# Own taps read by a sigmoid straight from PSUM, and the small operations of the scales regrouped, in a fused GroupNorm and dynamic depthwise convolution

### What is the reference?

```python
# x: (16, 32, 128, 128) float32
z   = group_norm(x, G=32, eps=1e-5)              # one group per channel: per image and channel
avg = z.mean(axis=(2, 3))
dyn = avg @ w1.T + b1                            # w1: (32*9, 32)
wk  = sigmoid(dyn).reshape(b * c, 1, 3, 3)       # a 3x3 kernel per image and channel
y   = depthwise_conv(z, wk, padding=1) + conv_bias
out = x + (z - y) * fscale * z + y
```

### What was edited?

Three things. The own slot's taps: four input rows join the three of the bias, so that the matrix product of `dyn` itself adds -1e30 to the values of the other slots; the sigmoid reads all 288 values from PSUM and gives 0 there; a fifth column of `sig`, filled once, holds the minus one of the centre tap, and one sum over five on VectorE gives what the mask, the sum and GpSimd's subtraction gave. The scales: gain and offset are rewritten over paired tiles, so that seven operations become four, with the bias terms prepared once at the start (`fill_sides`). The epsilon: added by ScalarE as it copies the variance out of PSUM. Some places in the programs of TensorE and ScalarE move by one group or less.

```diff
@@ constants, lay_out_weights @@
+    spread[:, BIASES:] = own & ((parity == 0) & (row == TAPS))[:, None]
-    put("phase", row[:, None] == phase[None, :])
-    put("own", own.astype(np.float32))
+    put("phase", np.where(row[:, None] < TAPS, row[:, None] == phase[None, :], (row[:, None] == TAPS) & same))
...
+    other = np.broadcast_to(NEVER * (1 - np.eye(SLOTS, dtype=np.float32))[:, None, :], (SLOTS, GROUPS * SETS, SLOTS))
+    wr = np.concatenate([wr.reshape(TAPS * C, -1), br.reshape(TAPS, -1), other.reshape(SLOTS, -1)]).astype(np.float32)
@@ TensorE: chain @@
-                    late = 3 if j == 2 else 0
-                    if at == 8 + late:
+                    if at == (11 if j == 2 else 9):
                         mean_even(j)
-                    if at == 9 + late:
+                    if at == (12 if j == 2 else 10):
                         mean_odd(j)
-                    if at == 12 + late:
+                    if at == (15 if j == 2 else 13):
                         spread_even(j)
-                    if at == 13 + late:
+                    if at == 14 and j > 2:
                         spread_odd(j)
@@ VectorE @@
             def own_taps(j):
-                dve.wait_ge(dyn_done, 2 * j + 1)
-                nc.vector.tensor_tensor(own_dyn[:], dyn_ps[:, 0:GROUPS * SETS * SLOTS].rearrange("p (a c) -> p a c", c=SLOTS),
-                                        const_of("own").unsqueeze(1).to_broadcast([PARTS, GROUPS * SETS, SLOTS]),
-                                        ALU.mult).then_inc(own_dyn_ready, 1)
-                dve.wait_ge(own_dyn_ready, j + 1)
-                nc.vector.tensor_reduce(dyn[:], own_dyn[:], AX_X, ALU.add).then_inc(dyn_ready, 1)
+                dve.wait_ge(sig_ready, j + 1)
+                nc.vector.tensor_reduce(less_one[:], sig[:], AX_X, ALU.add).then_inc(less_one_ready, 1)
...
+            nc.vector.tensor_copy(sig[:, :, SLOTS], const_of("centre")).then_inc(centres_filled, 1)
@@ ScalarE @@
             def copy_stats(j):
                 act.wait_ge(zstats_done, 2 * j + 1)
-                nc.scalar.activation(zstats[:].rearrange("p a g -> p (a g)"), zstats_ps, ACT.Identity).then_inc(zstats_copied, 1)
+                nc.scalar.activation(numbers[:, j % 2, VAR], zstats_ps[:, GROUPS:], ACT.Identity,
+                                     bias=eps[:, 0:1]).then_inc(zstats_copied, 1)
+                nc.scalar.activation(dev_mean[:], zstats_ps[:, 0:GROUPS], ACT.Identity).then_inc(zstats_copied, 1)
...
             def sigmoid(j):
-                act.wait_ge(dyn_ready, j + 1)
-                nc.scalar.activation(sig[:], dyn[:], ACT.Sigmoid).then_inc(sig_ready, 1)
+                act.wait_ge(dyn_done, 2 * j + 1)
+                at_least(act, less_one_ready, j)
+                nc.scalar.activation(sig[:, :, 0:SLOTS], dyn_ps[:, 0:GROUPS * SETS * SLOTS].rearrange("p (a c) -> p a c", c=SLOTS),
+                                     ACT.Sigmoid).then_inc(sig_ready, 1)
...
-                    if nxt and g == (4 if i < 2 else 2):
+                    if nxt and g == (4 if i < 2 else 3):
                         copy_averages(i + 1)
-                    if stats and g == (5 if i == 0 else 3):
+                    if stats and g == (5 if i == 0 else 4):
                         count(i + 2)
...
-                    if i < 2 and g == 7:
+                    if i < 2 and g == 6:
                         sigmoid(i + 1)
@@ GpSimd @@
+            def fill_sides():
+                nc.gpsimd.tensor_tensor(neg_fcb[:], neg_f, gates[:, 1], ALU.mult).then_inc(factors_ready, 1)
+                for k in range(2):
+                    nc.gpsimd.tensor_copy(numbers[:, k, CB], gates[:, 1]).then_inc(sides_filled, 1)
+                pool.wait_ge(factors_ready, 1)
+                nc.gpsimd.tensor_tensor(factors[:, 1], neg_fcb[:], ones[:, 0:GROUPS], ALU.add).then_inc(sides_filled, 1)
+                pool.wait_ge(sides_filled, 3)
+
             def deviation(j):
-                n = numbers[:, j % 2]
-                pool.wait_ge(zstats_copied, j + 1)
-                nc.gpsimd.tensor_tensor(n[:, VAR], zstats[:, 1], eps[:], ALU.add).then_inc(var_ready, 1)
-                pool.wait_ge(var_ready, j + 1)
-                nc.gpsimd.tensor_tensor(n[:, R], n[:, VAR], minus_half[:], ALU.pow).then_inc(r_ready, 1)
+                pool.wait_ge(zstats_copied, 2 * (j + 1))
+                nc.gpsimd.tensor_tensor(inv_std[:, j % 2], numbers[:, j % 2, VAR], minus_half[:], ALU.pow).then_inc(r_ready, 1)
...
             def scales(j):
                 n = numbers[:, j % 2]
-                nc.gpsimd.tensor_tensor(n[:, G1], neg_f[:], n[:, R], ALU.mult).then_inc(g1_ready, 1)
-                nc.gpsimd.tensor_tensor(one_more[:], n[:, R], ones[:, 0:GROUPS], ALU.add).then_inc(bias_ready, 1)
-                nc.gpsimd.tensor_tensor(offset[:, j % 2], gates[:, 1], neg_mean[:, j % 2], ALU.subtract).then_inc(gain_ready, 1)
+                r = inv_std[:, j % 2].unsqueeze(1).to_broadcast([PARTS, 2, GROUPS])
+                nc.gpsimd.tensor_tensor(n[:, G1:GP + 1], factors[:], r, ALU.mult).then_inc(g1_ready, 1)
                 pool.wait_ge(g1_ready, j + 1)
-
-                nc.gpsimd.tensor_tensor(roots[:], n[:, VAR:G1 + 1], n[:, R].unsqueeze(1).to_broadcast([PARTS, 2, GROUPS]),
-                                        ALU.mult).then_inc(roots_ready, 1)
-                nc.gpsimd.tensor_tensor(bias_part[:], n[:, G1], gates[:, 1], ALU.mult).then_inc(bias_ready, 1)
+                nc.gpsimd.tensor_tensor(roots[:], n[:, VAR:G1 + 1], r, ALU.mult).then_inc(roots_ready, 1)
+                nc.gpsimd.tensor_tensor(slope[:, j % 2], n[:, GP:CB + 1], shift[:, j % 2], ALU.subtract).then_inc(gain_ready, 1)
                 pool.wait_ge(roots_ready, j + 1)
                 nc.gpsimd.tensor_tensor(beta[:, j % 2], roots[:, 0], inv_neg_f[:], ALU.mult).then_inc(beta_ready, 1)
-                pool.wait_ge(bias_ready, 2 * (j + 1))
-                nc.gpsimd.tensor_tensor(gain[:, j % 2], bias_part[:], one_more[:], ALU.add).then_inc(gain_ready, 1)
 
             def scaled_taps(j):
-                pool.wait_ge(sig_ready, j + 1)
-                nc.gpsimd.tensor_tensor(less_one[:], sig[:], const_of("centre"), ALU.add).then_inc(less_one_ready, 1)
                 pool.wait_ge(less_one_ready, j + 1)
```

More of the change, by code:

```diff
@@ L50 @@
 PAIRS = GROUPS // PAIR
-INPUTS = TAPS * C + TAPS
+BIASES = TAPS * C + TAPS
+INPUTS = BIASES + SLOTS
+NEVER = -1e30
 _AT = {}
@@ L55 @@
 for _name, _width in (("average", PARTS), ("band", HALF), ("centre", GROUPS * SETS),
-                      ("spread", INPUTS), ("phase", PARTS), ("own", SLOTS), ("counts", 1)):
+                      ("spread", INPUTS), ("phase", PARTS), ("counts", 1)):
     _AT[_name] = (_N, _N + _width)
@@ L120, in lay_out_weights @@
                 br[ph, :, k, q, :] = b[:, :, kh, TAPS - 1 - k].transpose(1, 0)
-    wr = np.concatenate([wr.reshape(TAPS * C, -1), br.reshape(TAPS, -1)])
+    other = np.broadcast_to(NEVER * (1 - np.eye(SLOTS, dtype=np.float32))[:, None, :], (SLOTS, GROUPS * SETS, SLOTS))
+    wr = np.concatenate([wr.reshape(TAPS * C, -1), br.reshape(TAPS, -1), other.reshape(SLOTS, -1)]).astype(np.float32)
     gate = np.stack([fscale.reshape(SLOTS, GROUPS)[slot], conv_bias.reshape(SLOTS, GROUPS)[slot]], axis=1)
@@ L177, in build @@
         neg_fs = sb("neg_fs", [PARTS, GROUPS])
-        neg_f = sb("neg_f", [PARTS, GROUPS])
+        neg_fcb = sb("neg_fcb", [PARTS, GROUPS])
         inv_neg_f = sb("inv_neg_f", [PARTS, GROUPS])
@@ L192, in build, with neg_mean_of @@
         row_stats = sb("row_stats", [PARTS, 2, GROUPS, 2])
-        neg_mean = sb("neg_mean", [PARTS, 2, GROUPS])
+        shift = sb("shift", [PARTS, 2, 2, GROUPS])
         moments = sb("moments", [PARTS, 2, GROUPS])
         square = sb("square", [PARTS, GROUPS])
-        zstats = sb("zstats", [PARTS, 2, GROUPS])
-        numbers = sb("numbers", [PARTS, 2, 3, GROUPS])
-        VAR, G1, R = range(3)
+        dev_mean = sb("dev_mean", [PARTS, GROUPS])
+        factors = sb("factors", [PARTS, 2, GROUPS])
+        numbers = sb("numbers", [PARTS, 2, 4, GROUPS])
+        VAR, G1, GP, CB = range(4)
+        inv_std = sb("inv_std", [PARTS, 2, GROUPS])
         roots = sb("roots", [PARTS, 2, GROUPS])
         beta = sb("beta", [PARTS, 2, GROUPS])
[L202 to L205, removed]
+        slope = sb("slope", [PARTS, 2, 2, GROUPS])
+        neg_f = factors[:, 0]
+        def neg_mean_of(j):
+            return shift[:, j % 2, 1]
         avg = sb("avg", [PARTS, GROUPS])
@@ L208, in build @@
         avg_rows = sb("avg_rows", [INPUTS, PARTS])
-        own_dyn = sb("own_dyn", [PARTS, GROUPS * SETS, SLOTS])
-        dyn = sb("dyn", [PARTS, GROUPS * SETS])
-        sig = sb("sig", [PARTS, GROUPS * SETS])
+        sig = sb("sig", [PARTS, GROUPS * SETS, SLOTS + 1])
         less_one = sb("less_one", [PARTS, GROUPS * SETS])
@@ L248, in build @@
         zstats_copied = sem("zstats_copied")
-        var_ready = sem("var_ready")
```

(36 more changed lines are left out.)

### What did one profiled run look like?

One profiled execution on the slowest core, in us unless ns is written; L12 is line 12 of the kernel. 1 busy time (PEld: TensorE's weight loads), 2 busy tenths in 40 slices (PEclk: granted clock), 3 DMA queues, 4 the chain that ended last, 5 costly groups with the idle time before them and its releaser, 6 DMA issues.

```text
span 289.8 us, 9057 instructions
## 1 busy us (share of the span) xinstructions
PE 236.8 (82%) x3506; PEld 171.0 (59%) x3506; DVE 244.8 (84%) x584; ACT 208.9 (72%) x370; POOL 242.0 (84%) x333
## 2 busy tenths in 40 slices
PE   0089957797888888989797988888888979799891
PEld 0056835565666565667575766656566757577560
DVE  2878684976999999999999999999999999755655
ACT  2248675474797978787878878796978787987820
POOL 0242838839989999999999999999999999999983
PEclk9999995997999999999999999999999999999997
DMA  7999503484594959597896969595959743444456
GB/s 271 413 420 422 208 3 164 159 341 166 185 428 177 367 235 369 241 349 316 284 380 224 415 202 404 224 376 236 360 228 367 300 165 163 166 165 166 165 244 244
DMA packets 10376, 77.62 MB, mean 268 GB/s; under 512 B 1275, under 2 KB 1502, under 8 KB 2654
## 3 DMA queue, kind: packets, MB, share of 16 engines
q1 hardware_dynamic: 10334, 77.06, 67.8%
HBM read 39.30 MB, written 37.75 MB: 266 GB/s over the span
## 4 chain that ended last, share of the span: by engine, by line
POOL 43%; PE 28%; DVE 11%; issue 10%; ACT 4%; DMA 3%; SPq 0%; POOLq 0%; DVEq 0%; ACTq 0%
POOL outs L837 29%; PE conv_ps L422 18%; POOL numbers L787 5%; PE conv_ps L428 5%; DVE outs L577 4%; DVE pieces L520 3%; DMA xs<-x 3%; ACT linear L708 2%; POOL less_one L825 1%; DVE row_stats L527 1%; ACT xs L687 1%; POOL moments L797 1%; PE dyn_ps L408 1%; POOL moments L792 1%; POOL square L795 1%
## 5 line engine op out<-in xcount | busy, mean ns | idle before, releaser
L422 PE MATMUL conv_ps<-xs,taps 64*64 64x448 f32 x1536 | 223.8, 556 | 5.5 <-DVE taps L551 2.7
L837 POOL TENSOR_TENSOR outs<-outs,linear 128x1152 f32<-128x1152 f32 x63 | 166.0, 2643 | 4.1 <-DVE outs L577 3.9
L422 PEld LDWEIGHTS conv_ps<-xs,taps 64*64 64x64 f32 x1536 | 109.3, 136 | 40.2 <-issue 23.6
L577 DVE SCALAR_TENSOR_TENSOR outs<-xs,beta,conv_ps 128x576 f32<-128x576 f32 x128 | 102.8, 804 | 32.6 <-PE conv_ps L422 32.5
L428 PE MATMUL conv_ps<-xs,taps 64*64 64x128 f32 x1536 | 116.7, 278 | 0.0
L708 ACT ACTIVATE linear<-xs,offset,gain 128x576 f32<-128x576 f32 x128 | 109.0, 855 | 1.8 <-POOL outs L837 1.8
L520 DVE BATCH_NORM_STATS2 pieces<-xs 128x6 f32<-128x64 f32 (+1 forms) x256 | 102.3, 448 | 5.5 <-DMA xs<-x 5.5
L687 ACT ACTIVATE xs<-xs,neg_mean 128x594 f32<-128x594 f32 x128 | 99.1, 777 | 0.0
L428 PEld LDWEIGHTS conv_ps<-xs,taps 64*64 64x64 f32 x1536 | 93.8, 136 | 2.6 <-issue 1.9
L544 DVE TENSOR_TENSOR taps<-dyn_ps,tap 128x1512 f32<-128x1512 f32 (+1 forms) x19 | 27.8, 1476 | 0.7 <-POOL tap L828 0.7
L787 POOL TENSOR_TENSOR numbers<-numbers,minus_half 128x8 f32<-128x8 f32 x16 | 26.4, 1648 | 1.3
(11 more groups left out here) (59 smaller groups left out, 161.5 us busy)
## 6 DMA issues: line engine op xcount, KB each, us to landing
xs<-x SPq DMA_DIRECT2D x30, 1188.0 KB, 11.2
out<-outs SPq DMA_DIRECT2D x30, 1152.0 KB, 5.2
xs<-x SPq DMA_DIRECT2D x4, 594.0 KB, 6.0
out<-outs SPq DMA_DIRECT2D x3, 576.0 KB, 2.8
out<-outs SPq DMA_DIRECT2D x2, 288.0 KB, 2.6
cst<-const SPq DMA_DIRECT2D x1, 248.0 KB, 7.7
w1s<-w1r SPq DMA_DIRECT2D x1, 111.4 KB
gates<-gate SPq DMA_DIRECT2D x1, 8.0 KB
```

Of the source, the lines that this page charges most:

```text
L422: return nc.tensor.matmul(tile(i, g, taken)[:, START:BANK], taps[given, i % 2, at:at + HALF], xs[given, i % XBUFS, g, 0:PAIRED, 1 + shift: ...
L577: nc.vector.scalar_tensor_tensor(out=outs[:, i % OBUFS, g].rearrange("p (k w) -> p k w", w=COLS), in0=xs[:, i % XBUFS, g, :, 1:1 + COLS], ...
L837: nc.gpsimd.tensor_tensor(tile, tile, linear[:, PAIR * k:PAIR * (k + 1)].rearrange("p g n -> p (g n)"), ALU.add).then_inc(out_ready, 1)
```

### How fast was the old version?

| | |
|---|---|
| median of 3 runs | 290.19 us (290.15 to 291.61) |
| the profiled execution | 291.86 us, span 289.8 us |
| TensorE busy | 236.8 us, 82% |
| VectorE busy | 244.8 us, 84% |
| ScalarE busy | 208.9 us, 72% |
| GpSimd busy | 242.0 us, 84% |
| granted TensorE clock, mean | 0.976 |
| HBM traffic over the span | 266 GB/s |

### Did it help?

Run time went down by 3.4%.

The kernel with the change takes 281.16 us (median of 4 runs, 279.26 to 283.81) beside 290.23 us (median of 4) for the kernel before; the ratio is 0.9655, 95% interval 0.9557 to 0.9753. The ratios in this document compare the mean times of those runs of each kernel that lie within 1.5% of its fastest, so the run at 283.81 us is not in this one. The interval is wide because the runs of the new kernel differ, and the mean granted clock of TensorE differs with them: 0.995 in the two at 279.3 us, 0.976 and 0.977 in the two at 283.0 and 283.8 us. The profiled execution took 283.00 us at 0.976. The profiled execution before took 291.86 us at the same 0.976, so the two traces compare like with like. In both the granted clock is 1.00 from 90 to 260 us; the lower values lie between 40 and 80 us, in the start, and in the last slice.

What follows compares the result with a forecast made beforehand. The prediction took GpSimd to bound the kernel from the third image on, VectorE close behind. Going from 15.61 to about 15.0 us per image over some 12 images saves 7 us, giving 283.2 us, range 279.5 to 288.5.

Steps and rivals of the forecast that it cites:

- The period per image: Steady images: the limit passes from GpSimd to VectorE and GpSimd together, at about 15.0 us per image instead of 15.61.
- GpSimd bounds the kernel, and the 0.95 us per image taken from it are all on the path: From the third image on, GpSimd sets 15.61 us per image; its cut of 0.95 us brings it to 14.66 us.
- close behind: VectorE per image before the change: 14.9 us busy, with waits for convolution tiles of 0.23 and 0.39 us.
- The sigmoid: ScalarE reaches the sigmoid about 1 us earlier than at 171.2, so VectorE's sum of taps should find it done.
- The rival: Late sigmoid on ScalarE: VectorE stands 0.6 us or more per image, kernel takes 293 us; chance of slower 0.06.
- its own terms: GpSimd per image: minus-one 0.40 us and epsilon 0.24 us removed; scales from 1.14 us to 0.8 us.
- VectorE's busy time per image: VectorE loses the 0.45 us mask, its sum grows about 0.1 us: 14.6 us busy, some wait for tiles remaining.
- The sum over the images: Over some 12 images, going from 15.61 to about 15.0 us each saves 7 us.
- the start and the end: The first two images and the end, which TensorE sets, give or take under 1 us.

### Why the prediction had the time and not the mechanism

The forecast was 283.2 us (279.5 to 288.5), and the kernel took 281.16 us, 0.9655 of before. The period per image, forecast at 15.0 us, was measured at 15.12 us; before the change it was 15.64 us. The reason given for the step from one to the other does not hold. That the total came out near is in part luck, as the last point shows.

- **"GpSimd bounds the kernel, and the 0.95 us per image taken from it are all on the path": this step failed.** With that cut alone the period stayed at 15.62 us. GpSimd was full, but so were two others at the same 15.6 us. One was VectorE: it was called close behind, with 14.9 us of work per image, but it worked 15.0 us and waited 0.62 us for convolution tiles. These waits were read as room and were none; they are 0.22 and 0.39 us in the changed kernel too. The profile's chain of waits, which ran over GpSimd without a break, shows one full engine and not that others are as full. The other was TensorE's stop, told below. GpSimd is a limit all the same: with 1.04 us of idle work put back on GpSimd alone, the changed kernel went back to 15.61 us and to 0.9994 of the time before. The cut is needed and is not enough. The Trainium skill, "Perfetto Trace Analysis", "Identifying the Most-Contended Engine", calls the engine with the highest occupancy the most contended (for TensorE and DMA it goes by other measures) and says to optimize it first. By it GpSimd comes first here, with 38.83 us busy in 40 against VectorE's 38.06; optimizing it by itself gave nothing in the steady part.

- **The main cause of the steady gain, 5.2 of the 8.6 us between the spans, is that four things went together; any one of them left in place gives up most or all of it.** (1) GpSimd's 1.0 us per image. (2) VectorE's mask. (3) TensorE's stop at the mean. (4) The sigmoid's place on ScalarE. In the changed kernel, (1) put back alone gave a period of 15.61 us, (3) alone 15.63 us, (4) alone 15.62 us; in the kernel before it was 15.64 us. The first three held the kernel before. The fourth held nothing there, as the sigmoid came behind VectorE's sum; it would have become a limit with the change itself, since the sum now waits for the sigmoid. For (2) no run put the mask alone back. An idle product on VectorE that moved its sum by 1.13 us made an image 1.14 us longer, so VectorE is what is left at 15.12 us, and by this estimate the mask's 0.42 us would take it to about 15.5. With all four gone the period is 15.12 us. VectorE's mask and sum went from 0.86 to 0.44 us, and these 0.42 us are most of the 0.52 us by which the image got shorter.

- **TensorE's stop was missing from the prediction.** In the kernel before, TensorE stood 0.88 us at the product of the mean until VectorE had the row statistics, and the next convolution tile stood behind it. That tile and the close of the one before it led to VectorE's fourth product, which began 2.20 us after the end of the row statistics. On VectorE's own side there were 2.20 us of work between the two: a product, the mask, the sum, a group's statistics. So there were two ways of equal length. Cutting the mask alone turned 0.45 us of work into a wait of 0.42 us, and cutting GpSimd's work as well left that wait and the period as they were. With the mean half a group later, TensorE does the first half of the next tile before it asks, finds the statistics there, and the fourth product comes 1.76 us after them (166.92 to 168.68). The trace before showed the stop (0.88 us at the mean, and 0.78 us at the second moments). The Trainium skill, "PSUM — Partial Sum Buffer", "Engine vs sequencer instructions", states that matmuls start and complete in program order. The trace agrees: from 169.62 to 170.50 us no matmul started, although the tile behind the mean needed nothing of it and its place in PSUM had been free since 169.11.

- **The sigmoid: right, and more was at stake than was said.** The prediction held that the sum, which now waits for the sigmoid, would find it done, because the count was moved one group later on ScalarE. It ends 1 us before the sum. With ScalarE's places put back alone, VectorE stood 0.41 us per image at the sum and the period was 15.62 us. The rival, that a late sigmoid would make the kernel slower than before, did not come true even there: that kernel lost the steady gain, at 0.9904 of before, and no more.

- **The sizes.** GpSimd's cut was put at 0.95 us, though its own terms (0.40, 0.24, and 1.14 less 0.8) add up to 0.98. Counted from start to start it is 1.05 us: 0.43 for the minus one, 0.29 for the epsilon, and 0.33 for the scales, whose four operations, put at 0.8 us, take 0.81 where an addition follows at once. VectorE's busy time per image was put at 14.6 us; with the 0.61 us of waits the period of 15.12 us leaves 14.51.

- **The sum over the images was right by two misses that cancel.** The forecast was 7 us for some 12 images at about 0.6 us each, and under 1 us for the start and the end. From image 3's banded matrices to image 15's there are 12 periods, and they got 7.6 us shorter. But ten of them gained 0.52 us each, 5.2 us. The last two, in which VectorE has few or no statistics left, gained 2.4 us, from 30.38 to 28.01 us. There GpSimd's cut does pay by itself: alone, in the kernel before, it took them to 29.04 us, and with the idle work put back they took 31.23 us. The start won 1.0 us, within what starts differ by, and the end nothing.

- **The total time of a variant does not tell its period.** With GpSimd's and VectorE's cuts and the old places, the period was 15.65 us, as before, and the kernel still took 0.9788 of the time before. In its trace the last two periods are 1.8 us shorter, and image 3's matrices come 4.5 us earlier. What moves the start by so much was not tried and stays open.

### What carries over to other kernels?

When an engine is full and has no idle time, check whether others have the same period before counting a cut on it: an engine without idle time is a limit, not the only one, and in a balanced kernel several coincide (here three at 15.6 us, and a fourth that the change would have brought). Count an engine's steady waits for tiles with its work until a run shows that they shrink. A cut in one limit then shows up as a new wait on the same engine, of about the size of the cut (0.42 us on VectorE, 0.87 us on GpSimd), and following that wait back is the way to the next thing to move. Putting idle work back into the changed kernel tells a limit from a follower, where cutting in the old kernel cannot. Look above all for small matmuls in TensorE's program that wait for another engine's result: half a group later cost nothing here, and without it the steady gain was gone.

### What did the runs show of the hardware that was not expected?

- A sigmoid of 288 elements per partition straight from PSUM takes 0.39 us on ScalarE, and one of 72 elements from SBUF 0.26 us: four times the elements for 0.13 us.
- On GpSimd, in the steady part, an operation on 16 elements per partition takes 0.21 to 0.23 us, one on 8 elements 0.20 to 0.22 us. Pairing two operations saves nearly a whole one. Seven became four, and from the first to the addition behind them it went from 1.14 to 0.81 us; the second of the four starts 0.08 us after the end of the first, which it waits for, while operations that wait for nothing start 0.16 to 0.18 us after one another.
- A product of VectorE's with both operands in SBUF stood until an addition of GpSimd's was over. The idle product of 288 elements, `sig` by `sig`, took 0.45 to 0.47 us in the four images where no addition was under way at its start. In the other twelve it ended 0.31 to 0.33 us after the addition that was under way, and took 1.09 to 2.10 us. In the one image in which an addition started during the product, the addition took 2.86 us, where the others took 2.62 to 2.66. The old mask, a product of as many elements with `dyn` in PSUM, took 0.45 or 0.46 us in every image, in 11 of 16 of them wholly inside such an addition. That the two operands in SBUF make the difference is argued from this pair; no run changed only that. The profile names no wait here: the time stands as a longer instruction.
- The name of a wait's releaser can mislead: with both cuts in the kernel before, the trace put a stop of TensorE's down to ScalarE's centring that ended at 158.16, although that centring is of an image that TensorE comes to only later; the product on VectorE that frees the tile had ended at 158.04, just before TensorE went on at 158.19.
